# Output projection with six of eight pairs of heads as high and low fp32r products

## The diff under test

For six of the eight pairs of heads, the output projection now multiplies parts: `VS` and `wo` are each split into a high part (ScalarE copy to fp32r) and a low part (VectorE subtraction, written over the original), and three fp32r products take the place of one f32 product. The last two pairs stay f32. The parts are made during the last step. `wo` is loaded in the last step but one. Buffers are laid out anew: the high and low parts of W1 lie where `Pt` is, so the cast of W1 waits until all sums are done. In the tail, quarters 2 and 3 of the projection stand ahead of the first MLP product. The diff, cut:

```diff
...
 LAST = A[0] + A[1] + A[2] + SUM + A[3] + A[4] + dve_item("invert") + A[5] + ROWS2 + \
-       [(None, "normalise", 0), (21, "column", 0), (22, "inverse", 0), (23, "out", 0),
-        (None, "norm", 0), (31, "turn", 0), (None, "spread", 0)]
+    dve_item("wo_low") + dve_item("v_low", 0) + dve_item("normalise") + dve_item("v_low", 1) + \
+    [(21, "column", 0), (22, "inverse", 0)] + dve_item("v_low", 2) + \
+    [(23, "out", 0), (None, "norm", 0)] + dve_item("v_low", 3) + [(31, "turn", 0), (None, "spread", 0)]
...
 NORM_AT = 27
+
+SPLIT_HEADS = 6
+SPLIT_HIGH = {5: "wo", 7: 0, 11: 1, 23: 2, 27: 3}
...
-TAIL_PE = [("out part", 0), ("lora", 0), ("lora", 1), ("out part", 1), ("column", 1), ("ffn1", 0), ("inverse", 1), ("turn", 1),
-           ("lora", 2), ("lora", 3), ("out", 2), ("ffn1", 1), ("turn", 2), ("ffn2", 0), ("out", 3), ("ffn1", 2),
-           ("turn", 3), ("ffn2", 1), ("ffn1", 3), ("ffn2", 2), ("ffn2", 3), ("ffn2", 4)]
+TAIL_PE = [("out part", 0), ("lora", 0), ("lora", 1), ("out part", 1), ("column", 1), ("inverse", 1), ("lora", 2), ("lora", 3),
+           ("out", 2), ("turn", 1), ("out", 3), ("ffn1", 0), ("turn", 2), ("ffn1", 1), ("ffn2", 0), ("turn", 3), ("ffn1", 2),
+           ("ffn2", 1), ("ffn1", 3), ("ffn2", 2), ("ffn2", 3), ("ffn2", 4)]
 TAIL_M = [("lora", 0), ("lora", 1), ("out", 1), ("column", 1), ("inverse", 1), ("lora", 2), ("lora", 3), ("out", 2),
-          ("ffn2", 0), ("out", 3)] + [("ffn2", n) for n in range(1, 5)]
-TAIL_DVE = [("h3_low", 0), ("lora", 0), ("lora", 1), ("w_low", 0), ("out", 1), ("statistics", 1), ("column", 1), ("w_low", 1),
-            ("shift", 1), ("inverse", 1), ("lora", 2), ("lora", 3), ("h3_low", 1), ("w_low", 2), ("w_low", 3), ("out", 2),
-            ("statistics", 2), ("hidden", 0), ("shift", 2), ("hidden", 1), ("hidden", 2), ("hidden", 3), ("h3_low", 2),
-            ("ffn2", 0), ("out", 3), ("statistics", 3), ("shift", 3), ("hidden", 4), ("hidden", 5), ("h3_low", 3),
+          ("out", 3)] + [("ffn2", n) for n in range(5)]
+TAIL_DVE = [("h3_low", 0), ("lora", 0), ("lora", 1), ("w_low", 0), ("out", 1), ("column", 1), ("inverse", 1), ("statistics", 1),
+            ("w_low", 1), ("shift", 1), ("lora", 2), ("lora", 3), ("w_low", 2), ("w_low", 3), ("out", 2), ("statistics", 2),
+            ("h3_low", 1), ("shift", 2), ("out", 3), ("statistics", 3), ("hidden", 0), ("shift", 3), ("hidden", 1),
+            ("h3_low", 2), ("hidden", 2), ("hidden", 3), ("ffn2", 0), ("h3_low", 3), ("hidden", 4), ("hidden", 5),
             ("ffn2", 1), ("hidden", 6), ("hidden", 7), ("ffn2", 2), ("ffn2", 3), ("ffn2", 4)]
-TAIL_ACT = [("w_high", 0), ("w_high", 1), ("gelu", 0), ("norm", 1), ("gelu", 1), ("turn", 1), ("w_high", 2), ("w_high", 3),
-            ("gelu", 2), ("norm", 2), ("gelu", 3), ("turn", 2), ("gelu", 4), ("norm", 3), ("gelu", 5), ("turn", 3),
+TAIL_ACT = [("w_high", 0), ("w_high", 1), ("norm", 1), ("w_high", 2), ("w_high", 3), ("turn", 1), ("norm", 2), ("gelu", 0),
+            ("norm", 3), ("gelu", 1), ("turn", 2), ("gelu", 2), ("gelu", 3), ("turn", 3), ("gelu", 4), ("gelu", 5),
             ("gelu", 6), ("gelu", 7)]
...
         xres = sb("xres", [P, NT, D])
-        VS = sb("VS", [P, NP, S])
+        VS_l, VS = shared([("VS_l", [P, SPLIT_HEADS, S], f32r)], [("VS", [P, NP, S], f32)])
         rb = sb("rb", [P, S])
...
                                            operands(1))
-        w1_h, w1_l, *even_pair = shared([(n, [P, KD, HID], f32r) for n in ("w1_h", "w1_l")], operands(0))
-        mrows, Vp1, hid_l = shared([("mrows", [P, S], f32r), ("Vp1", [P, NT, P], f32)], [("hid_l", [P, 2, NH, QT], f32r)])
+        vs_even, hid_h, *even_pair = shared([("vs_even", [P, 4, S], f32r)], [("hid_h", [P, 2, NH, QT], f32r)], operands(0))
+        mrows, Vp1, wo_h, hid_l = shared([("mrows", [P, S], f32r), ("Vp1", [P, NT, P], f32), ("wo_h", [P, SPLIT_HEADS, D], f32r)],
+                                         [("hid_l", [P, 2, NH, QT], f32r)])
         k_high, k_low, q_high, q_low = ((even_pair[n], odd_pair[n]) for n in range(4))
-        wd, silu_bc, ws, ws_h, ws_l, hid_h, Pt = shared(
+        wd, silu_bc, ws, ws_h, ws_l, w1_h, w1_l, Pt = shared(
             [("wd", [P, KD, 2, R], f32), ("silu_bc", [P, KD, P], f32),
              ("w_swap_sb", [P, 2, P], f32), ("w_swap_h", [P, 2, P], f32r), ("w_swap_l", [P, 2, P], f32r)],
-            [("hid_h", [P, 2, NH, QT], f32r)], [("Pt", [P, P_RING, HALF], f32)])
+            [(n, [P, KD, HID], f32r) for n in ("w1_h", "w1_l")], [("Pt", [P, P_RING, HALF], f32)])
         guard, wv, wv_h, wv_l, hid, acc = shared(
...
         h3T, c_h = shared([("h3T", [P, KD, S], f32)], [("c_h", [P, 2, S], f32r)])
-        wo, c_l = shared([("wo", [P, NP, D], f32)], [("c_l", [P, 2, S], f32r)])
+        wo_l, wo, c_l = shared([("wo_l", [P, SPLIT_HEADS, D], f32r)], [("wo", [P, NP, D], f32)], [("c_l", [P, 2, S], f32r)])
         nbuf, n2buf, rot = shared([("nbuf", [P, NT, D], f32)], [("n2buf", [P, NT, D], f32)], [("rot", [P, 2, S], f32)])
         D_sb, swapped = shared([("D_sb", [P, 2 * LORA, KD, P], f32)], [("swapped", [P, 2, S], f32)])
-        obuf, cos_sin = shared([("obuf", [P, QUARTERS, TPQ, D], f32)], [("cos_sin", [P, 2, S], f32)])
+        obuf, vs_rest, cos_sin = shared([("obuf", [P, QUARTERS, TPQ, D], f32)], [("vs_rest", [P, 2, S], f32r)],
+                                        [("cos_sin", [P, 2, S], f32)])
         sums, h3_l = shared([("sums", [P, HALF], f32)], [("h3_l", [P, 2, KD, QT], f32r)])
...
+        wo_high, wo_low, v_high, v_low = (sem(n) for n in ("wo_high", "wo_low", "v_high", "v_low"))
+
+        def vs_split(f):
+            return vs_even[:, f, :] if f < 4 else vs_rest[:, f - 4, :]
...
                     sp.dma_start(Vp[1 - u][:, :, :], VS[:, p + 1, :]).then_inc(v_in[1 - u], 16)
-                if p == NP - 1:
-
-                    sp.wait_ge(pv_done, PV * p + 1)
-                    sp.dma_start(wo[:, :, :], w_out).then_inc(wo_in, 16)
                 if p > 0:
                     finish(p - 1)
+                if p == NP - 2:
+
+                    sp.wait_ge(proj_ready, 4 * (NP - 1))
+                    sp.wait_ge(t_used, T_AT["score", p, 2 * NT + 3] + 1)
+                    sp.dma_start(wo[:, :, :], w_out).then_inc(wo_in, 16)
                 if p in W_PIECES:
...
                 pe.wait_ge(norm_done, NORMED)
-                pe.wait_ge(m_used, M_AT["inverse", NP - 1, TPQ * q // TPH] + 1)
+                pe.wait_ge(wo_low, 1)
+                pe.wait_ge(v_low, q + 1)
                 for t in parts:
-                    for f in range(NP):
-                        mm = pe.matmul(bank[:, t * D:(t + 1) * D], VS[:, f, (TPQ * q + t) * P:(TPQ * q + t + 1) * P],
-                                       wo[:, f, :], start=(f == 0), stop=(f == NP - 1))
+                    tokens = slice((TPQ * q + t) * P, (TPQ * q + t + 1) * P)
+                    for f in range(SPLIT_HEADS):
+                        values_of, weights = (vs_split(f)[:, tokens], VS_l[:, f, tokens]), \
+                            (wo_h[:, f, :], wo_l[:, f, :])
+                        for v, w in PASSES:
+                            pe.matmul(bank[:, t * D:(t + 1) * D], values_of[v], weights[w],
+                                      start=(f == 0 and (v, w) == PASSES[0]), stop=False)
+                    for f in range(SPLIT_HEADS, NP):
+                        if f == NP - 1:
+                            pe.wait_ge(m_used, M_AT["inverse", NP - 1, TPQ * q // TPH] + 1)
+                        mm = pe.matmul(bank[:, t * D:(t + 1) * D], VS[:, f, tokens], wo[:, f, :], start=False,
+                                       stop=(f == NP - 1))
                 if TPQ - 1 in parts:
...
+            def high_of_wo():
+
+                act.wait_ge(wo_in, 16)
+                act.activation(wo_h[:, :, :], wo[:, 0:SPLIT_HEADS, :], ACT.Copy).then_inc(wo_high, 1)
+
+            def high_of_values(q):
+
+                cols = slice(q * QT, (q + 1) * QT)
+                act.wait_ge(norm_done, SPLIT_HEADS)
+                act.activation(vs_even[:, :, cols], VS[:, 0:4, cols], ACT.Copy)
+                act.activation(vs_rest[:, :, cols], VS[:, 4:SPLIT_HEADS, cols], ACT.Copy).then_inc(v_high, 1)
+
             def take_sum(p):
...
                         output(p - 1, 1)
+                    if p == NP - 1 and j in SPLIT_HIGH:
+                        if SPLIT_HIGH[j] == "wo":
+                            high_of_wo()
+                        else:
+                            high_of_values(SPLIT_HIGH[j])
                     if p == NP - 1 and j == NORM_AT:
...
+                act.wait_ge(add_done, ADDS * NP)
                 act.wait_ge(m_used, M_AT["lora", NP - 1, n] + 1)
...
                 dve.tensor_tensor(VS[:, p, :], VS[:, p, :], rb[:, :], ALU.mult).then_inc(norm_done, 1)
+
+            def low_of_wo():
+
+                dve.wait_ge(wo_high, 1)
```

(13 more changed lines are left out.)

## The program it belongs to

```python
h = layernorm(x) * (1 + ca) + sa
x = x + ga * (attention(layernorm(h)) @ w_out.T + h)   # softmax attention, rotary q and k
h = layernorm(x) * (1 + cb) + sb
x = x + gb * ffn(h)                                    # gelu(h @ W1' + b1) @ W2' + b2
```

## The kernel as it stood

| | |
|---|---|
| time, median of 3 runs | 492.07 us (486.77, 492.07, 492.41) |
| time of the profiled execution | 487.56 us |
| its span, slowest core | 485.8 us (cores: 474.6 to 485.8) |
| granted TensorE clock, mean of a core | 0.975 to 0.993 |
| TensorE busy | 460.1 us, 95% |
| VectorE busy | 344.7 us, 71% |
| GpSimd busy | 335.4 us, 69% |
| ScalarE busy | 226.2 us, 47% |

### Its profile

How to read it: one execution, slowest core, us unless ns; L and a number is a source line. 1 busy time by engine, 2 the same in 40 slices (tenths; PEclk the granted TensorE clock), 3 DMA queues, 4 the chain that set the end, 5 groups by cost and what they waited for, 6 DMA issues and landing times.

```text
span 485.8 us, 7703 instructions; the slowest of 8 cores (474.6 to 485.8 us)
## 1 busy us (share of the span) xinstructions
PE 460.1 (95%) x2764; PEld 279.4 (58%) x2764; DVE 344.7 (71%) x533; ACT 226.2 (47%) x445; POOL 335.4 (69%) x273
## 2 busy tenths in 40 slices
PE   4896999889999999999999999999999998999997
PEld 4574654445545455454554545545544574989997
DVE  2678869697789788878878978888753125676442
ACT  1252544444553645436454364543563323755560
POOL 2148608859889989998998998998899919202100
PEclk8599999999999999999999999999999899999999
DMA  7700030000130121111012011011004000000001
GB/s 196 220 2 0 0 110 0 2 1 2 45 81 20 44 58 41 46 47 55 11 36 87 12 46 46 0 45 47 1 2 132 2 1 0 1 2 10 13 23 43
DMA packets 13317, 18.57 MB, mean 38 GB/s; under 512 B 5728, under 2 KB 9312, under 8 KB 13024
## 3 DMA queue, kind: packets, MB, share of 16 engines
q1 hardware_dynamic: 12432, 16.45, 11.1%
q10 hardware_dynamic: 848, 1.64, 1.1%
HBM read 12.66 MB, written 1.11 MB: 28 GB/s over the span
## 4 chain that ended last, share of the span: by engine, by line
PE 80%; DVE 9%; DMA 4%; issue 3%; ACT 2%; ACTq 0%; DVEq 0%
PE O L776 20%; PE T L731 16%; PE M L541 9%; PE T L744 5%; PE R L495 5%; PE M L615 4%; DVE mxp L1202 4%; PE T L615 4%; PE M L589 4%; DMA VS<-in_w_mod 3%; PE T L524 2%; PE T L556 1%; PE R L589 1%; PE O L647 1%; DVE q_low L1194 1%
## 5 line engine op out<-in xcount | busy, mean ns | idle before, releaser
L1075 POOL TENSOR_TENSOR acc<-acc,Pt 128x512 f32<-128x512 f32 x192 | 249.9, 1322 | 23.9 <-ACT Pt L928 12.7
L928 ACT ACTIVATE Pt<-T 128x512 f32<-128x512 f32 x256 | 135.6, 605 | 151.2 <-PE T L744 151.1
L1202 DVE TENSOR_REDUCE mxp<-M 128x2 f32<-128x1024 f32 x120 | 146.9, 1224 | 50.6 <-PE M L541 47.2
L776 PE MATMUL O<-Pt,Vp 128*64 128x512 f32 x512 | 126.1, 611 | 0.0
L776 PEld LDWEIGHTS O<-Pt,Vp 128*64 128x64 f32 x512 | 31.3, 137 | 61.3 <-issue 40.7
L541 PE MATMUL M<-k_high,q_high 64*128 64x512 f32 x251 | 59.3, 453 | 5.5 <-DVE mxp L1202 4.9
L541 PEld LDWEIGHTS M<-k_high,q_high 64*128 64x128 f32 x251 | 24.5, 183 | 63.2 <-DVE mxp L1202 31.9
L1075 POOL TENSOR_TENSOR acc<-Pt 128x512 f32<-128x512 f32 x32 | 40.5, 1287 | 18.6 <-ACT Pt L928 18.6
L998 POOL TENSOR_TENSOR rstd<-ve,neg_half 128x4 f32<-128x4 f32 (+1 forms) x8 | 9.2, 1147 | 62.7 <-DVE ve L1111 62.7
L731 PE MATMUL T<-q_high,k_high 64*128 64x512 f32 x256 | 51.6, 398 | 0.2 <-ACT VS L816 0.2
L731 PE MATMUL T<-q_high,k_low 64*128 64x512 f32 x256 | 50.5, 390 | 0.0
(11 more groups left out here) (197 smaller groups left out, 696.7 us busy)
## 6 DMA issues: line engine op xcount, KB each, us to landing
Vp<-VS SPq DMA_DIRECT2D x8, 512.0 KB, 2.9
rb<-inverse_sums SPq DMA_DIRECT2D x14, 256.0 KB, 3.9
w_sb<-in_w SPq DMA_DIRECT2D x8, 256.0 KB, 3.1
xt<-in_x SPq DMA_DIRECT2D x2, 512.0 KB, 8.6
VS<-in_w_mod ACTq DMA_DIRECT2D x1, 1024.0 KB, 15.9
wp<-in_w_pair SPq DMA_DIRECT2D x8, 128.0 KB, 3.1
cos_sin<-in_rope SPq DMA_DIRECT2D x1, 1024.0 KB, 13.8
wo<-in_w_out SPq DMA_DIRECT2D x1, 1024.0 KB, 4.9
```

The source lines that it names most:

```text
L776: mm = pe.matmul(OB[DH * h:DH * h + DH, :], Vp[u][:, k, DH * h:DH * h + DH], Pt[:, (2 * i + h) % P_RING, :], start=(k == 0), stop=(k == NT ...
L928: act.activation(Pt[:, j % P_RING, :], bank[:, :], ACT.Exp, scale=SCALE).then_inc(t_used, 1)
L1075: added = pool.tensor_tensor(sl, Pt[:, (j - 2 + h) % P_RING, :] if k == 1 else sl, Pt[:, (j + h) % P_RING, :], ALU.add)
L1202: dve.tensor_reduce(mxp[:, part, at:NT:TPH, m % 2], MM[:, :, :], AX.X, ALU.max).then_inc(m_used, 2)
```

## Forecast, written ahead of the run

TensorE was taken as the bound from about 415 us. A gain of 3.5 us less 0.9 us gave 2.6 us, less perhaps 0.5 us about 2 us: 489.5 us, with a range of 484 to 493 us.

## Timing with the edit

Slower: a run takes 0.83% more time than it did.

The changed kernel takes 492.44 us, the kernel before 488.27 us (medians of 6 runs each). The ratio is 1.0083, with a 95% interval of 1.005 to 1.0116: slower by 0.8%, some 4 us. It was forecast about 2 us faster. The profiled execution took 490.86 us, with a span of 488.7 us on its slowest core.

What follows compares the result with a forecast made beforehand.

Steps and rivals of the forecast that it cites:

- The splits were to be hidden: Last attention step: about 8 us of copies on ScalarE and 9 us of subtractions on VectorE, both idle over half the time.
- The way to a loss that the prediction named: Last attention step: copies hold up exponentials, starve GpSimd and TensorE, all 8 us of ScalarE paid, TensorE's clock falls; 498 us.
- The gain of the products: Output projection: twelve products a quarter change, each 0.072 us cheaper, so 0.87 us less a quarter, 3.5 us over four.
- TensorE was to be the bound in the tail: From about 415 us TensorE works without a gap, so the projection's price counts nearly in full.
- the new order of the MLP was to keep enough distance: Tail: with the MLP moved back, its order still keeps enough distance; no loss was reckoned for that.
- the inverse of the last sums: Tail: with the MLP moved back, it has no work in front of it; some 0.5 us taken off the gain.
- The wait before the LoRA products: Around 410 to 415 us they already wait for VectorE, so quarter 1's first half gives back 0.43 us.
- the half us for delayed exponentials: Last attention step: perhaps 0.5 us lost to delayed exponentials, lowering the gain from 2.6 to about 2 us.

## Afterwards

### Why the prediction was wrong

The main cause: VectorE's new subtractions, with both inputs in SBUF, slow GpSimd's additions in the last step of the attention, and GpSimd was the engine that the column sums wait for (TensorE's sums of what GpSimd has added up). Times here count from the first exponential of that step, as medians of the eight cores. Added alone to the kernel before, the same subtractions move the sums of the first half of the tokens from 22.6 to 26.2 us and the end of the program from 127.0 to 131.8 us; the changed kernel has 26.2 and 131.5 us; the changed kernel with the subtractions cut to slivers has 22.6 and 126.2 us, and a whole time of 0.9995 of before (0.996 to 1.003).

- **The splits were to be hidden, as VectorE and ScalarE are idle more than half of the last step.** This step failed. It saw that GpSimd was the busy engine, 4.86 of 5 us, and asked only whether ScalarE's copies would starve it. It took 1.22 us for 1,024 elements on VectorE from the tail, where GpSimd is idle. Beside GpSimd's additions such a subtraction took 2.3 us, one of 512 elements 1.75 us in place of 0.69 us, and an addition 1.79 us in place of 1.39 us on the mean. Maxima over the same elements, one input in SBUF, left the additions at 1.39 us. So it is not VectorE's time that was short. The price stood in the trace of the kernel before. The same subtraction of 512 elements, both inputs in SBUF, runs there beside GpSimd's additions, and later with GpSimd idle (start us, us):

```profile
410.60 1.75 DVE L1293 TENSOR_TENSOR h_l<-h3T,h_h 128x512 fp32r<-128x512 f32 x1
...
429.67 0.68 DVE L1293 TENSOR_TENSOR h_l<-h3T,h_h 128x512 fp32r<-128x512 f32 x1
```

- **What the delay became.** Nine additions took 3.6 us longer. On the slowest core TensorE stood 3.6 us before the column sums and was then granted 0.50 to 0.75 of its clock from 385 to 395 us. With sixteen useless products of constants in that wait, the median core ended 2.7 us earlier, though the sums were as late as ever: in that profile the clock is more than half of the loss of 4.5 us. In the whole time these sixteen products won back 1.1 us, less than the runs can tell apart (ratio 1.0061 in place of 1.0083), so the clock's share of the whole loss stays open.
- **The way to a loss that the prediction named** had the wrong mechanism. Delayed exponentials were to pay 8 us, for 498 us; the sixteenth exponential of the step ended 15.5 us behind the first in both kernels. The fall of the clock behind an idle TensorE was the part that held.
- **The gain of the products, 0.87 us a quarter**, was right: a half quarter took 2.99 us in place of 3.46 us, twice 0.47 us.
- **TensorE was to be the bound in the tail, so that this gain counts nearly in full, and the new order of the MLP was to keep enough distance.** This failed too. Behind the first LoRA product lie two and a half quarters, 2.2 us of gain. Yet without the subtractions that stretch takes 75.6 us, against 74.95 us before. TensorE is idle 4.7 us there in place of 3.3 us, and on seven of the eight cores the clock falls a second time. With the new order and plain f32 products, the cores on which it falls took 77.4 us and the others 75.8 us, so 1.6 us more. On the slowest core of the changed kernel TensorE waits twice 0.8 us for ScalarE in the MLP and 0.9 us for the inverse of the last sums, for which 0.5 us was reckoned. Even without the contention the median core gains 0.8 us from the last step to the end, not 2, and no difference shows in the whole time.
- **The wait before the LoRA products** grew from 1.3 to 1.8 us, about the 0.43 us that were taken off for it.
- **The number.** The forecast of 489.5 us is 492.07 us, the median of three runs of the kernel before, less 2.6 us; the half us for delayed exponentials is not in it. Six runs put that kernel at 488.27 us. That the measured 492.44 us lies within the range of 484 to 493 us is luck: the range took in the spread of the runs, and the time went the other way.

### What to carry to other kernels

Before work goes to an idle VectorE, look at what GpSimd does in the same stretch, and count the SBUF inputs of the new instructions: with two, both engines pay, and the price has to be read from a stretch in which both work. If GpSimd is what TensorE waits for, even a few us of such work land on the critical path, and the clock can double the bill. Work with one SBUF input fits beside it. When products are moved in a fixed order, look at the waits that they used to cover: here the new order put two of them close together, and on 4 to 7 of the eight cores the clock fell behind them.

### What the runs showed of the hardware

- With the subtractions cut to slivers, a VectorE subtraction of six elements per partition with two SBUF inputs took 1,235 ns beside GpSimd's additions of 1,280 ns, and one of four elements 0.15 us right behind another. That fits a port that is held for a whole instruction. The Trainium skill, "SBUF — State Buffer", section "Who interferes with whom", says that the port pair which VectorE and GpSimd share is an exclusive lock; the trace agrees for these two engines, with the loss on both sides (1.75 for 0.69 us, and 1.79 for 1.39 us).
- A VectorE subtraction of 512 elements with one of its two inputs in PSUM, the memory of TensorE's results, took 0.68 us beside GpSimd's additions, and they stayed at 1,266 to 1,295 ns.
- The clock's price could be bought back: sixteen useless products ahead of a wait made the stretch from the last step's first exponential to the end 2.7 us shorter on the median core, 131.5 to 128.8 us, and the ratio 1.0061 in place of 1.0083 (the intervals overlap). On three of the eight cores the clock fell all the same.
